# Mixing tiles gathered into layer 0, and edge tiles ordered by rank

**Profiler page.** How to read it: one execution, slowest core, us unless ns; L and a number is a source line. 1 busy time by engine, 2 the same in 40 slices (tenths; PEclk the granted TensorE clock), 3 DMA queues, 4 the chain that set the end, 5 groups by cost and what they waited for, 6 DMA issues and landing times.

```text
span 3227.7 us, 34117 instructions
## 1 busy us (share of the span) xinstructions
PE 2329.1 (72%) x8923; PEld 1646.0 (51%) x8923; DVE 1406.6 (44%) x3188; ACT 1623.7 (50%) x3910; POOL 1645.8 (51%) x1745
## 2 busy tenths in 40 slices
PE   0767567767777776659466787777777656899999
PEld 0543454545555455545245455555555544455567
DVE  8899113323333333317413333333333312898721
ACT  7300445655656565546445655655565552565422
POOL 0002666666666666650466666666666663244300
PEclk9886778888788887778678877788788776699999
DMA  6200333333333333343333333333333335410001
GB/s 165 80 0 28 96 98 92 100 97 95 96 100 97 98 97 95 98 113 79 107 96 94 100 98 97 97 95 101 95 100 92 96 98 140 111 43 17 1 17 64
DMA packets 101271, 280.80 MB, mean 87 GB/s; under 512 B 29211, under 2 KB 43369, under 8 KB 97088
## 3 DMA queue, kind: packets, MB, share of 16 engines
q0 software_dynamic: 75904, 210.74, 22.9%
q1 hardware_dynamic: 12184, 55.08, 6.4%
q10 hardware_dynamic: 13000, 12.80, 1.4%
HBM read 252.91 MB, written 25.60 MB: 86 GB/s over the span
## 4 chain that ended last, share of the span: by engine, by line
PE 37%; another core or an unknown queue 22%; DVE 17%; issue 13%; ACT 10%; DMA 1%; DVEq 1%; SPq 0%; ACTq 0%; POOL 0%
PE ps L1042 16%; ACT arena_b L697 4%; PE ps L1061 4%; DVE arena_a L1296 3%; PE ps L1262 3%; DVE arena_a L1297 3%; PE ps L1161 2%; PE ps L1128 2%; ACT big L699 2%; PE ps L1150 2%; PE ps L1078 2%; DVE big L1629 1%; PE ps L1105 1%; DVE big L1733 1%
## 5 line engine op out<-in xcount | busy, mean ns | idle before, releaser
L566 POOL DMA_INDIRECT big<-table,arena_a x1568 | 1509.7, 963 | 980.3 <-issue 444.8
L1042 PE MATMUL ps<-big 128*125 x3968 | 1091.2, 426 | 527.3 <-issue 373.4
L1042 PEld LDWEIGHTS ps<-big 128*125 128x125 f32 x3968 | 822.5, 211 | 765.2 <-issue 629.2
L1629 DVE TENSOR_TENSOR big<-ps,big 125x257 f32 x496 | 211.2, 426 | 1543.6 <-remote 1074.7
L697 ACT ACTIVATE arena_b<-iota_row,arena_a 128x125 f32<-128x125 f32 x1984 | 601.6, 386 | 70.3 <-remote 26.9
L699 ACT ACTIVATE big<-arena_b,ones 128x1000 f32<-128x1000 f32 x248 | 280.1, 1129 | 60.8 <-remote 38.0
L1061 PE MATMUL ps<-arena_b,nodes 128*125 128x384 f32 x400 | 203.4, 631 | 28.1 <-issue 28.1
L1683 DVE RECIPROCAL nodes<-nodes 125x512 f32<-125x512 f32 x50 | 167.7, 3354 | 1.7
L594 POOL TENSOR_TENSOR arena_b<-arena_b,head 125x512 f32<-125x512 f32 x50 | 55.0, 1102 | 164.5 <-DVE head L1741 164.5
L1061 PEld LDWEIGHTS ps<-arena_b,nodes 128*125 128x125 f32 x400 | 84.2, 233 | 103.0 <-issue 86.3
L720 ACT ACTIVATE nodes<-nodes 125x512 f32<-125x512 f32 x50 | 31.6, 632 | 189.2 <-DVE nodes L1687 116.5
(11 more groups left out here) (387 smaller groups left out, 3116.4 us busy)
## 6 DMA issues: line engine op xcount, KB each, us to landing
big<-table,arena_a POOLq DMA_INDIRECT x1568
table<-nodes SPq DMA_DIRECT2D x9, 1120.0 KB
nodes<-table SPq DMA_DIRECT2D x4, 1680.0 KB
nodes<-table ACTq DMA_DIRECT2D x50, 125.0 KB
mix_rows<-nodes ACTq DMA_DIRECT2D x50, 125.0 KB
nodes<-in_x_dram SPq DMA_DIRECT2D x5, 1120.0 KB
big<-mix_rows SPq DMA_DIRECT2D x5, 1120.0 KB
nodes<-in_x_dram SPq DMA_DIRECT2D x10, 560.0 KB
```

What stands on the lines that cost most here:

```text
L566: pool.indirect_dma_start(gat[:, GRP * slot + k, 0:D], None, table[l], bass.IndirectOffsetOnAxis(ap=s_dst[:, n:n + 1], axis=0)).then_inc(s ...
L1042: mm = pe.matmul(ps[0:PT, SUM_BANKS[q % SB], 0:257], onehot[:, ROUND * (r % 2) + QS * k + n, :], gat[:, bass.ds(slots[QS * k + n], 1), :]. ...
L1629: dve.tensor_tensor(at, ps[0:PT, SUM_BANKS[q % SB], 0:257].unsqueeze(1), at, ALU.add).then_inc(s("agg_added"), 1)
```

**Old kernel.**

| what | value |
|---|---|
| median of 3 runs | 3228.3 us (3222.01 to 3231.2) |
| the profiled execution, its own time | 3229.57 us |
| its span, mean granted TensorE clock | 3227.7 us, 0.823 |
| busy: TensorE (PE), VectorE (DVE), ScalarE (ACT), GpSimd (POOL) | 2329.1, 1406.6, 1623.7, 1645.8 us |
| first and last gather | 298.3 us, 2701.1 us |
| gathers of layer 0, of layer 1, by stretches | about 298 to 1434 us, about 1566 to 2702 us |
| GpSimd's waits for free ring slots (SPq L473) | 317.8 us |
| chain that ended last: PE, unknown queue, DVE, issue, ACT | 37%, 22%, 17%, 13%, 10% |

**Computes.**

```python
def _gnn_layer(x, row, col, W, b, g, beta):          # called twice, row = src, col = dst
    neigh = x[col]
    agg = jax.ops.segment_sum(neigh, row, num_segments=n)
    deg = jnp.maximum(jax.ops.segment_sum(jnp.ones((row.shape[0],), x.dtype), row, num_segments=n), 1.0)[:, None]
    h = (x + agg / deg) @ W.T + b
    ...
    return jax.nn.silu(hn)
...
edge_index = jnp.stack([src, dst])
xn = _layernorm(x, axis=-1)
x = x + _L0_gnn_ref(xn, edge_index, ...) + _L0_mix_ref(xn[None], ...)[0]
x = x + _L0_ffn_ref(_layernorm(x, axis=-1)[None], ...)[0]
```

**Change tried.** Every edge tile's size is counted, and the tiles are renumbered by rank of size (smallest first) before the sort; a table of ranks is made and each edge's bin replaced by its rank. A tile's quads end at the latest at five times its number, counted back from the last. All 50 mixing tiles run in layer 0's gathers, one slot behind every 8 products; layer 1's gathers have none. One-hots are made two groups ahead of the products. The first seven sort levels on VectorE now stand behind the row statistics. Semaphores are shared in groups; packed tile numbers are kept for each layer. The core of the diff:

```diff
-IDLE_LOG = 12
-IDLE_STEP = 82
-assert 0 <= 50 * IDLE_STEP * NQ - NQ * 2 ** IDLE_LOG < 2 ** IDLE_LOG
+QUADS_A_TILE = 5
+SUMMED = 34
+EQ_RING = 4
...
-NM = NT // 2
-EARLY = (0, 3)
+NM = NT
+HALVES = 2 * NSL // ROUND
+AHEAD = 2
...
-def window(step, slot, early):
-
-
-    rounds = NSL // ROUND
-    for i in range(early):
-        slot(i)
-    for r in range(rounds):
-        step(r)
-        if early + r < SLOTS:
-            slot(early + r)
-    for i in range(early + rounds, SLOTS):
-        slot(i)
+def parity_count(t):
+
+    return t // 2 + 1
+
+
+def window(step, slot):
+
+
+    for half in range(max(HALVES, SLOTS)):
+        if half < HALVES:
+            step(half)
+        if half < SLOTS:
+            slot(half)
...
-            for t in range(1, NT + 1):
+            for t in range(1, SUMMED):
...
+                def onehots(grp, l=l):
+                    made = (grp - RG + 1) * (GRP // QS) + NQ * l
+                    if made > 0:
+
+                        act.wait_ge(s("agg_made"), made)
+                    for k in range(GRP):
+                        ins = act.activation(away[:, k, :], iota_row[:, :], ACT.Abs, bias=s_row[:, grp * GRP + k:grp * GRP + k + 1])
+                    ao.link(ins)
+                    ao.link(act.activation(onehot[:, GRP * (grp % RG):GRP * (grp % RG + 1), :], away, ACT.Relu, scale=-1.0, bias=ones[:, 0:1]))
+                    act.sem_inc(s("onehot_ready"), 1)
+
+                def onehots_ahead(half):
+                    if half == 0:
+                        for grp in range(AHEAD):
+                            onehots(grp)
+                    if half + AHEAD < NSG:
+                        onehots(half + AHEAD)
...
-                window(onehots, mix_slot, EARLY[l])
-                act.sem_inc(s("mix_tiles_done"), 1)
+                if l == 0:
+                    load_rows(0)
+                    load_rows(1)
+                    window(onehots_ahead, mix_slot)
+                    act.sem_inc(s("mix_tiles_done"), 1)
+                else:
+                    for half in range(HALVES):
+                        onehots_ahead(half)
...
+            pe.wait_ge(s("counts_ready"), 2)
+            pe.matmul(ps[:, 7, 0:NT + 1], ones[0:PT, :], counts[0:PT, :], start=True, stop=True).then_inc(s("stats_made"), 1)
+            pe.wait_ge(s("ranks_ready"), 1)
+            for k in range(2):
+                mm = pe.transpose(ps[0:NT, 6, k * P:(k + 1) * P], sizes[:, 2 * k, :], ident[:, :])
+            mm.then_inc(s("stats_made"), 1)
+            for t in range(NT):
+                pe.wait_ge(s("eq_made"), t + 1)
+                for k in range(2):
+                    mm = pe.matmul(ps[0:PT, k, 0:EQ // 2], ident_b[:, :], eq_ring[t % EQ_RING][:, k * EQ // 2:(k + 1) * EQ // 2], start=(t == 0), stop=(t == NT - 1))
+                mm.then_inc(s("eq_used"), 1)
+            pe.wait_ge(s("perm_made"), 1)
+            pe.matmul(ps[:, 7, 0:NT], rank_cols[:, 0:1].to_broadcast([NT, P]), perm[:, :], start=True, stop=True)
+            pe.matmul(ps[0:1, 7, P:P + NT], rank_cols[:, 2:3], perm[:, :], start=True, stop=True)
+            pe.matmul(ps[0:NT, 7, 2 * P:2 * P + 1], perm_step[:, :], rank_cols[:, 2:3], start=True, stop=True).then_inc(s("stats_made"), 1)
+
+            pe.wait_ge(s("keys_made"), 1)
...
+                def products(half, l=l):
+                    r = half // 2
+                    if half % 2 == 0:
+                        load_numbers(r)
+                    for k in (0, 1) if half % 2 == 0 else (2, 3):
+                        quad_of(r, k)
...
+            link(dve.tensor_copy(bin_b, bin_f))
+            link(dve.tensor_copy(ident_b[:, :], ident[0:PT, 0:PT]))
+            for t in range(SUMMED, NT):
+                link(dve.tensor_scalar(eq_ring[2 + t % 2], bin_b, float(t), 0.0, ALU.is_lt, ALU.add, accum_out=counts[0:PT, t:t + 1]))
+            do.mark(dve.memset(counts[0:PT, NT:NT + 1], float(EQ)))
+            do.wait()
+            dve.sem_inc(s("counts_ready"), 1)
+
+            def take_ranks():
+
+                size, order, rank = (sizes[:, k, :] for k in range(3))
+                to_tile = bins[:, 0, :]
+                dve.wait_ge(s("stats_made"), STATS["totals"])
+                held = bins[:, 1, :]
+                do.mark(dve.tensor_copy(held, ps[:, 7, 0:NT + 1]))
+                do.mark(dve.memset(to_tile[:, 0:1], 0.0))
+                do.wait()
+                do.mark(dve.tensor_tensor(to_tile[:, 1:SUMMED], held[:, 1:SUMMED], held[:, 0:SUMMED - 1], ALU.subtract))
+                do.mark(dve.tensor_copy(to_tile[:, SUMMED:NT + 1], held[:, SUMMED:NT + 1]))
+                do.wait()
+                link(dve.tensor_tensor(size, to_tile[:, 1:NT + 1], to_tile[:, 0:NT], ALU.subtract))
+                link(dve.scalar_tensor_tensor(out=order, in0=size, scalar=64.0, in1=bin_id[:, 0:NT], op0=ALU.mult, op1=ALU.add))
+                link(dve.tensor_tensor(less, order.unsqueeze(1).to_broadcast([P, NT, NT]), order.unsqueeze(2).to_broadcast([P, NT, NT]), ALU.is_lt))
+                link(dve.tensor_reduce(rank, less, AX.X, ALU.add))
+                dve.sem_inc(s("ranks_ready"), 1)
+                for t in range(NT):
+                    if t >= EQ_RING:
+                        dve.wait_ge(s("eq_used"), t - EQ_RING + 1)
+                    dve.tensor_scalar(eq_ring[t % EQ_RING], bin_b, float(t), rank[0:PT, t:t + 1], ALU.is_equal, ALU.mult).then_inc(s("eq_made"), 1)
+                    if t == EQ_RING:
+                        dve.wait_ge(s("stats_made"), STATS["turns"])
+                        do.mark(dve.tensor_copy(rank_cols[:, 0:2].unsqueeze(2), ps[0:NT, 6, 0:2 * P].rearrange("p (k c) -> p k c", c=P)[:, :, 0:1]))
+                        do.mark(dve.tensor_copy(rank_cols[:, 2:3], lane[0:NT, :]))
+                        do.wait()
+                        link(dve.tensor_scalar(perm[:, :], iota_row[0:NT, 0:NT], rank_cols[:, 1:2], None, ALU.is_equal))
+                        do.mark(dve.tensor_tensor(perm_step[:, 0:NT - 1], perm[:, 1:NT], perm[:, 0:NT - 1], ALU.subtract))
+                        do.mark(dve.memset(perm_step[:, NT - 1:NT], 0.0))
+                        do.wait()
+                        dve.sem_inc(s("perm_made"), 1)
+                dve.wait_ge(s("eq_used"), NT)
+                bin_halves = bin_i.rearrange("p (k c) -> p k c", k=2)
+                link(dve.tensor_scalar(bin_halves, ps[0:PT, 0:2, 0:EQ // 2], 1024.0, None, ALU.add))
+                link(dve.tensor_scalar(bin_i, bin_i, 20, None, ALU.logical_shift_left))
+                link(dve.tensor_tensor(keys.bitcast(I32)[0:PT, 0, 0:EQ], bin_i, code, ALU.bitwise_or))
+                dve.sem_inc(s("keys_made"), 1)
+                dve.wait_ge(s("stats_made"), STATS["ranked"])
+                do.mark(dve.tensor_copy(sizes[:, 0, :], ps[:, 7, 0:NT]))
+                do.mark(dve.tensor_copy(first_tile[:, :], ps[0:1, 7, P:P + NT]))
+                do.mark(dve.tensor_copy(tile_step[:, :], ps[0:NT, 7, 2 * P:2 * P + 1]))
...
-                    link(dve.tensor_tensor_scan(quads_to[:, T], quads[:, T], ones[:, 0:NT], 0.0, ALU.add, ALU.mult))
-                    link(dve.tensor_scalar(idle[:, 0:1], quads_to[:, NT:NT + 1], -1.0, float(NQ), ALU.mult, ALU.add))
-                    link(dve.tensor_scalar(ceil_i, bin_id[:, :], idle[:, 0:1], float(IDLE_STEP), ALU.mult, ALU.mult))
-                    link(dve.tensor_scalar(ceil_i, ceil_i, IDLE_LOG, None, ALU.arith_shift_right))
-                    do.mark(dve.tensor_tensor(quads_to, quads_to, ceil_i, ALU.add))
-                    do.mark(dve.tensor_tensor(idle[:, T], ceil_i[:, T], ceil_i[:, 0:NT], ALU.subtract))
+                    do.mark(dve.tensor_scalar(moved[:, T], quads[:, T], -1.0, None, ALU.mult))
+                    do.mark(dve.tensor_scalar(idle[:, T], bin_id[:, T], float(QUADS_A_TILE), None, ALU.mult))
+                    do.mark(dve.memset(quads_to[:, NT:NT + 1], float(NQ)))
+                    do.mark(dve.tensor_scalar(held, held, 1.0, None, ALU.max))
+                    do.wait()
+                    link(dve.tensor_tensor_scan(quads_to[:, NT - 1:0:-1], moved[:, NT:1:-1], idle[:, NT - 1:0:-1], float(NQ), ALU.add, ALU.min))
+                    link(dve.tensor_tensor(idle[:, T], quads_to[:, T], quads_to[:, 0:NT], ALU.subtract))
...
-                window(additions, mix_slot, EARLY[l])
+                if l == 0:
+                    window(additions, mix_slot)
+                else:
+                    for half in range(HALVES):
+                        additions(half)
```

More of the change, by code:

```diff
@@ L77 @@
 NORM_TILES = dict(zip(GRAM_TILES, ((12, 14), (14, 20), (20, 22), (22, 28), (28, 31), (31, 37), (37, 41), (41, 47), (47, 50), (50, 50), (50, 50), (50, 50))))
+STATS = {"totals": 1, "turns": 2, "ranked": 3, "means": 4, "mu": 5, "gram": 6, "off": 7, "cw": 9, "bnsums": 10, "ends": 11}
+FOLD = {"bx": 1, "lb": 2, "wx": 3, "wc": 5}
+FED = {"tok": 1, "osT": 2, "attn": 3}
 class Order:
@@ L262, in gps_kernel @@
```

(83 more changed lines are left out.)

103 lines of the change are left out of this document (48 added, 55 removed).

**Forecast.** The prediction took TensorE with its partners to bound both gather stages before, and GpSimd to bind layer 1 after. Its sum was 3228 + 60 + 130 - 130 = 3288 us, between 3180 and 3410.

**After the run.** The kernel now needs 6.2% more time.

| | before | after |
|---|---|---|
| median (3222.01 to 3239.99 and 3418.01 to 3437.99, 8 runs each) | 3228.67 us | 3433.04 us |
| span of the profiled execution | 3227.7 us | 3424.8 us |
| first gather starts | 298.3 us | 342.2 us |
| gather stage of layer 0, of layer 1 | 1136.3, 1134.5 us | 1313.3, 1114.7 us |
| between the stages; after the last gather | 132.1; 526.6 us | 137.2; 517.5 us |

The ratio is 1.0621 (95% interval 1.0598 to 1.0644). The 197.1 us of span are 43.9 ahead of the first gather, +177.0 in layer 0, +5.1 between the layers, -19.8 in layer 1 and -9.1 behind the last gather. So 25 tiles more cost 177 us in one stage, and 25 tiles fewer gave back 20 us in the other.

What follows compares the result with a forecast made beforehand.

Steps and rivals of the forecast that it cites:

- layer 0: Gather stage with all 50 mixing tiles: 1036 us of TensorE work plus remaining waits, 1265 us, 130 us more.
- layer 1: Gather stage without mixing: GpSimd's 975 us bind, taken as 1005 us with ring start and end and lower clock, 130 less.
- the preamble: VectorE's path to the first gather: ranking passes about 55 us, plus a few us waiting for rows; 60 us more.
- waits for free slots: Gather stages: GpSimd's time beyond about 975 us is waiting for the ring of 32 chunks, freed at TensorE's pace.
- the 345 us of waits: TensorE's idle time or waits per old gather stage; closer slots fill part, half or more stays in layer 0.
- Rank order: Gather stages: equal five quads of each ranked tile smooth the ring, which no longer binds; no time given.
- The way to the other side: Layer 0: nearly full clock and filled waits give 1180 us, total 3190 us; chance of faster 0.27.

**Why the direction was right and the size wrong.**

**The main cause: the stage that lost its mixing gave back only 20 us, as lighter consumers hardly shorten it, and the stage that got the mixing grew by 177 us.** The forecast was +130 us for layer 0, -130 for layer 1 and +60 for the preamble: 3288 us. Measured were +177, -20 and +44, with -4 elsewhere, and a median of 3433 us, above the range. With the mixing alone split over both layers again, and all other parts of the change kept, the kernel took 3262 us with stages of 1132 and 1131 us: the move of the mixing is 171 us of the loss, and the rest, 32 us, goes with the longer preamble. So the direction came right in part by luck: in the forecast the two stages cancelled out and the preamble alone made the kernel slower, while in the result the preamble's 44 us are the smaller part.

**Layer 1, the step that failed.** The prediction took the least time of the gathers as GpSimd's busy time plus its short issue gaps, 784 x 1.25 = 975 us, and put its waits for free slots down to TensorE, so that lighter consumers would bring 1005 us. It took 1115. The kernel without any mixing beside the gathers still needs 1.42 us for each, and nothing done to the other engines' work brought it near 975:

| change in layer 1 alone, or in both layers | its stage |
|---|---|
| none (784 gathers) | 1115 us |
| 48 chunks of ring for 32 | 1114 us |
| products read a fixed array | 1111 us |
| one product of four (both layers) | 1107 us |
| no one-hots and one product of four | 1097 us |
| 392 gathers, all the consumers' work | 576 us |

GpSimd's waits stayed at 130 to 148 us in all the rows with 784 gathers. So neither the consumers' work nor the ring's size by itself was the limit: all of that work fits beside half of the gathers in 576 us, while 784 gathers with next to none of it need 1097. The 25 mixing tiles of layer 1 had therefore been nearly free, 20 us in 1134. The waits of before had a hint of it: for 520 of 1050 us of layer 1's gathers VectorE waited for a "remote" releaser, which is no busy engine.

What sets that pace is shown in part only. It is not the transfers: in every one of these kernels the last packet of a gather ends 1.5 us after its instruction in the median of layer 1, and under 5 us at the most. What the engines wait for is a chain of signals. In layer 1 additions start 9.7 us behind the start of their quad's last matmul in the median. The trace records a part of the signals themselves: of TensorE's 100 that it has there, 48 come over 2 us behind the recorded end of their matmul, and of ScalarE's 195 and VectorE's 180 none. As the ends of matmuls are modelled, these matmuls may also have ended later than recorded. With a quarter of the products the gap stood instead between two instructions of ScalarE that wait for nobody else, 8.7 us again and again.

One link of the chain is the program's own, and the prediction did not have it. SyncE waits for the products of a group before it frees the group's place, and only then tells TensorE of the second group behind it. In layer 1 a group's rows had landed about 9 us in the median before SyncE told of them, and with 48 chunks of ring 31 us, so the longer ring only held more rows that TensorE had not been told of. TensorE waited for this news for 209 of 1000 us. Every kernel here has this order, four groups of one-hots and four banks of sums. Whether 784 gathers could run near 975 us with the landed groups told at once, or with more of the other two, was not run.

When the signals come late is open too. In layer 1 after, the long waits tend to end when GpSimd stops: of ScalarE's 44 idle times over 5 us in layer 1's gathers 34 end within a pause of GpSimd, and of VectorE's 77 some 29, though its pauses make up 13% of the stage (146 us). Where each group had half of the gathers, so that GpSimd paused every 7 gathers and not every 18, the additions came 3.5 us behind and ScalarE had 2 such idle times left. That fits signals which are held up while GpSimd issues gathers without a break. But GpSimd's pauses end through the same chain, so their falling together does not say which causes which, and with lighter consumers it is gone: with one product of four 8 of ScalarE's 72 such idle times end within a pause, and with no one-hots as well 5 of VectorE's 118. No run spread the gathers out: what holds the signals up stays open.

**Layer 0, right in its direction, 48 us short.** The prediction added 490 us of mixing to 546 of products, let the clock rise, and kept two thirds of the 345 us of waits: 1265 us. It took 1313. TensorE was busy for 980 us of it, under the 1036 forecast, and the granted clock did rise, from 0.80 to 0.86 over the stage. But its idle time is 1313 - 980 = 333 us, as in the 1136 us stage before (800 busy, 336 idle): all of the waits stayed, none were filled by twice as many slots. Nor does TensorE's work set the stage, on which the prediction had built its sum: with three quarters of the products gone, about 240 us of TensorE's work, it shrank by 43 us only, while a reciprocal of 3.35 us a tile cut to 16 of its 512 columns gave 83. Each slot passes from TensorE to ScalarE to VectorE and back in a fixed order of program, and there is one slot every 10.6 us instead of 18.3. The two runs fit a ring that waits for that round and not for the busiest engine; how much of the round's length is late signals was not separated from the work in it.

**The preamble, 16 us too long.** Sixty were forecast, 44 measured. Of the few us that were added for waits for rows nothing shows in VectorE's waits ahead of the first gather. The passes were sized at 0.6 to 0.8 us each, some 47 us for 67; in the kernel after they are 16 counts, not 17, and 50 equality passes, 35 us together (VectorE's groups of the first 343 us):

```profile
L1349 DVE TENSOR_SCALAR_CACHE_REDUCE arena_a<-arena_b 125x800 bf16<-125x800 bf16 x16 | 15.8, 986 | 0.6
L1374 DVE TENSOR_SCALAR arena_b<-arena_b 125x800 bf16<-125x800 bf16 x26 | 10.0, 423 | 0.4 <-DVE arena_b L1382 0.2
L1374 DVE TENSOR_SCALAR arena_a<-arena_b 125x800 bf16<-125x800 bf16 x24 | 9.2, 423 | 0.0
```

**Rank order**, which the prediction gave nothing, is worth next to nothing here: together with the one-hots made ahead the stages were 4 to 5 us shorter, within what one stage varies from run to run.

**The way to the other side**, a nearly full clock and filled waits in layer 0, would have needed 1180 us there. With the forecast's other terms that is 3228 + 60 + 44 - 130 = 3202 us in all, and not the 3190 that it gives. The clock rose to 0.86 only, and the waits stayed.

**What to carry to other kernels.**

Work that rides in a stage that something else holds at its length is nearly free, and moving it out gives back next to nothing. Find that length first by halving the thing that streams and by emptying its consumers, not by adding busy times, and then read in which order the program passes its signals on: a longer ring is no use while the news of what has landed is held back. A wait of the streaming engine "for a free slot" does not make the slower-looking consumer the limit: here no consumer was full, the waits ended at "remote", and lighter consumers gave 8 to 18 us of 1115. Here an even split over two equal stages was best of the two tried, since on one side alone the second half of the work cost 171 us.

**What was unexpected of the hardware.**

- 128-row gathers of 1 KB rows took 0.95 us busy and 0.30 us of issue each, and their rows had landed 1.46 us after the instruction in the median. Yet, in this program's order of signals, 784 of them took 1115 us, 1.42 us each, and still 1097 us with consumers nearly idle (TensorE 23%, ScalarE 0%, VectorE 10%).
- TensorE's signal can be seen 10 to 20 us after its matmul is recorded over, while such gathers run: additions started 9.7 us behind the start of the last matmul in the median where GpSimd paused every 18 gathers, 3.5 us where it paused every 7, at nearly the same number of gathers in a microsecond (0.70 and 0.68) and with the other engines fuller. ScalarE's wait for its own signal took 8.7 us several times in a row, and there its end is recorded and not modelled.
- The granted clock was 0.87 to 0.88 where TensorE was busy 76%, 0.73 at 51%, 0.50 at 23% and 0.94 at 83%; the stages did not follow it: the clock of layer 1 fell from 0.79 to 0.73 and its stage still became 20 us shorter.
